# A fused attention and state-space block: B and C products in pairs, B and C rows replicated by DMA, and half of the C products on GpSimd

### What does this kernel compute?

```python
# layer 0: attention with a conditioned output
xn = layer_norm(x, norm_w, norm_b)
q, k, v = heads(xn @ q_w + q_b), heads(xn @ k_w + k_b), heads(xn @ v_w + v_b)   # 16 heads of 16
att = softmax(einsum('bnhl,bmhl->bnmh', q, k) + mask, axis=2)
y = einsum('bnmh,bmhl->bnhl', att, v)
h = layer_norm(y, sb_norm_w, sb_norm_b) * (1 + scale) + shift                   # from cond
x = x + silu(h) @ out_w + out_b
# layer 1: state-space layer, DI = 512 channels, N = 16 states
xn = layer_norm(x, ln_g, ln_b) * (1 + scale) + shift
x_in, z = split(xn @ in_proj_w.T)
u = silu(causal_conv4(x_in) + conv_b)
dt_r, B, C = split(u @ x_proj_w.T, [64, 80])
dt = softplus(dt_r @ dt_proj_w.T + dt_proj_b)
for t in range(64):
    h = h * exp(dt[t][:, None] * A) + (dt[t] * u[t])[:, None] * B[t][None, :]    # (512, 16) a sequence
    y[t] = einsum('bdn,bn->bd', h, C[t])
y = (y + u * D_param) * silu(z)
out = x + gate * (y @ out_proj_w.T)
```

### Which lines change?

- GpSimd makes the B products in pairs: one instruction for two units, into a `bu` ring of eight.
- C products are made in pairs too: of each quad the first two on GpSimd, the last two on VectorE. Before, GpSimd made one unit of a quad in 12 quads of 16, VectorE all others.
- B and C rows are written to DRAM (`bc_rows`) and come back replicated over 32 channels by DMA; the eight spreading matmuls and eight copies are gone. The order of partitions in a unit is now channel by state, and a chunk is loaded block by block with a semaphore for each block.
- Softplus is taken as max(x, 0) + ln(1 + exp(-|x|)); its bias comes in through a row of ones in `xd`. VectorE's cap is gone, and the product of step size and u goes from VectorE to GpSimd.
- Values are projected in two products of four sequences in place of four of two. The output bias comes in by a matmul in place of GpSimd's adds.
- The gated outputs of chunks 2 and 3 overwrite their gates (`zs`), and Z2 and Z3 are projected after the output projection. Places of side work in the engines' orders are shifted.

```diff
-BU_RING, HP_RING = 4, 8
+BU_RING, HP_RING = 8, 8
...
-        sel_bc, sel_b2 = sb("sel_bc", R + 2 * NS, 2 * NG, P), sb("sel_b2", P, P)
+        sel_b2 = sb("sel_b2", P, P)
...
-        pre, u2, zs, yz = sb("pre", P, 2, TOK), sb("u2", P, IC, TOK), sb("zs", P, IC, TOK), sb("yz", P, IC, TOK)
+        pre, u2, zs, yz01 = sb("pre", P, 2, TOK), sb("u2", P, IC, TOK), sb("zs", P, IC, TOK), sb("yz01", P, 2, TOK)
+        yz = [yz01[:, 0], yz01[:, 1], zs[:, 2], zs[:, 3]]
...
-            def load_chunk(c, tile):
-
-                src = staged[bass.ds(tile, 1), c].rearrange("o w (q d) t -> d (o w) q t", q=QD)
-                for w in range(2):
-                    for n in range(SG):
-                        sp.dma_start(rep4[SD * n:SD * n + SD, c % 2, w], src[:, w]).then_inc(rep_ready[c % 2], 16)
+            def load_chunk(c, tile, blocks=range(QD)):
+
+                src = staged[bass.ds(tile, 1), c].rearrange("o w (q d) t -> (o w) q d t", q=QD)
+                for q in blocks:
+                    for w in range(2):
+                        sp.dma_start(rep4[:, c % 2, w, q], src[w, q].unsqueeze(1).broadcast_to([SD, SG, TOK])).then_inc(rep_ready[c % 2][q], 16)
+
+            def save_bc(tile):
+                sp.dma_start(bc_rows[bass.ds(tile, 1)].rearrange("o n t -> (o n) t"), xd[R:R + 2 * NS]).then_inc(bc_saved, 16)
+
+            def load_rows(dst, tile, first, there):
+
+                rows = bc_rows[bass.ds(tile, 1), first:first + SG].rearrange("o n t -> (o n) t")
+                sp.dma_start(dst, rows.unsqueeze(0).broadcast_to([SD, SG, TOK])).then_inc(there, 16)
...
+                    load_chunk(0, next_tile, (0, 1))
+                    sp.wait_ge(bc_saved, bc_there)
+                    load_chunk(0, next_tile, (2, 3))
+                    sp.wait_ge(dtu_ready, dtu_there[3])
+                    store_chunk(3, next_tile)
+                    for g in range(NG):
+                        if work.scan:
+                            sp.wait_ge(bu_ready, b_used[g])
+                        load_b(g, next_tile)
+                        if not work.scan:
+                            load_c(g, next_tile)
+                        elif g < NG - 1:
+                            sp.wait_ge(ch_ready, c_used[g])
+                            sp.wait_ge(pool_ch, c_used[g])
+                            load_c(g, next_tile)
...
+                slots = bu[:, k % BU_RING:k % BU_RING + 2]
+                nc.gpsimd.tensor_tensor(slots, rep4[:, c % 2, 1, q:q + 2], b_rep[:, g].unsqueeze(1).broadcast_to([P, 2, TOK]), ALU.mult).then_inc(bu_ready, 1)
...
+                pool.wait_ge(scanned, i * UNITS + (n * QD + 2))
+                slots = hp[:, n * QD % HP_RING:n * QD % HP_RING + 2]
+                nc.gpsimd.tensor_tensor(slots, slots, c_rep[:, n % NG].unsqueeze(1).broadcast_to([P, 2, TOK]), ALU.mult).then_inc(pool_ch, 1)
+
+            def times_step(j, products, m):
+
+                products.taken(pool, f"DT{m}")
+                pool.wait_ge(u_ready, j * IC + (m + 1))
+                nc.gpsimd.tensor_tensor(stage[:, m % 2, 1], stage[:, m % 2, 0], u2[:, m], ALU.mult).then_inc(dtu_ready, 1)
...
-            def times_c(i, products, k):
-                if k % QD == 0 and k // QD in POOL_C:
-                    return
-                if k < NG * QD and k % QD < 2:
-                    products.taken(vec, f"C{k // QD}")
-                vec.wait_ge(scanned, i * UNITS + (k + 1))
-                slot = hp[:, k % HP_RING]
-                v.tensor_tensor(slot, slot, c_rep[:, k // QD % NG], ALU.mult).then_inc(ch_ready, 1)
+            def times_c(i, n):
+
+                k = n * QD + 2
+                if n < NG:
+                    vec.wait_ge(c_there[n], i * 16 + 16)
+                vec.wait_ge(scanned, i * UNITS + (k + 2))
+                slots = hp[:, k % HP_RING:k % HP_RING + 2]
+                v.tensor_tensor(slots, slots, c_rep[:, n % NG].unsqueeze(1).broadcast_to([P, 2, TOK]), ALU.mult).then_inc(ch_ready, 1)
```

More of the change, by code:

```diff
@@ L36 @@
 SP_CAP = 40.0
-BU_RING, HP_RING = 4, 8
+BU_RING, HP_RING = 8, 8
+QUADS = IC * NG
 FINISH_AT, STAGED_AT = 2, 3
-OUT_AT = (10, 15)
-SHIFT_AT = (2, 10, 17, 20, 34, 36, 44, 46)
-Y_AT = (30, 31, 59, 62)
+OUT_AT = (9, 13)
+SHIFT_AT = (2, 12, 17, 20, 34, 36, 43, 45)
+Y_AT = (30, 31, 57, 59)
 YS_AT, YM_AT, HS_AT = 0, 2, (8, 13)
 X1_AT, X1S_AT, X1M_AT = 16, 16, 17
-X_AT, XM_AT, MASK_AT = 23, 29, 51
-V_AT = (61, 61, 63, 63)
+X_AT, XM_AT, MASK_AT = 21, 24, 51
+V_AT = (60, 61)
 CONV_AT, SILU_AT = (27, 28, 31, 32), (29, 30, 33, 34)
[L52 to L56, removed]
+ZS_AT = (54, 55, 10, 11)
+STEP_AT = (40, 41, 48, 49)
+EXP_AT = (3, 14, 19, 22, 36, 39, 44, 46)
+TURNED_AT = (13, 19, 23, 28, 38, 42, 47, 50)
 YR_AT, YZ_AT = 2, (3, 3, 4, 4)
@@ L60 @@
 MIX_AT = (22, 22, 23, 23)
-XR_AT, XZ_AT, AFFINE_AT = 24, (29, 30, 33, 36), (55, 58)
-Q_AT, K_AT, C_AT = (60, 60), (60, 61), (0, 0, 2, 2)
+XR_AT, XZ_AT, AFFINE_AT = 21, (24, 24, 25, 25), (37, 38)
+Q_AT, K_AT = (50, 52), (57, 58)
 PRE_AT, THU_AT = (26, 27, 30, 31), (28, 29, 32, 34)
[L64 to L68, removed]
+KEEP_AT = (57, 58)
+THZ_AT = (53, 54, 9, 10)
+XD_AT, SP_AT = 38, (39, 40, 47, 48)
+DTU_AFTER = (11, 11, 13, 13)
 BEHIND = {
[2 rows of a table removed]
[2 rows of a table added]
     8: ("DT0", "T4", "DT1", "PV4", "T5"), 9: ("S6", "S7", "PV5", "DT2"), 10: ("T6", "DT3", "PV6"),
[2 rows of a table removed]
[1 row of a table added]
 }
-POOL_C = (0, 1, 2, 3, 4, 7, 9, 10, 11, 12, 13, 15)
 PARTS = {"XN": ("XN0", "XN1"), "YN": ("YN0", "YN1"), "O": ("O0", "O1"), "X": ("X0", "X1")}
 ORDER = tuple(p for names in BEHIND.values() for name in names for p in PARTS.get(name, (name,)))
-KINDS = {"scan": ("C", "Z2", "Z3"), "middle": ("YN", "O", "X0", "X1", "XD", "U", "Z0", "Z1", "DT", "B"), "attention": ("S", "T"), "ahead": ("XN", "Q", "K", "V")}
+KINDS = {"scan": ("Z2", "Z3"), "middle": ("YN", "O", "X0", "X1", "XD", "U", "Z0", "Z1", "DT"), "attention": ("S", "T"), "ahead": ("XN", "Q", "K", "V")}
 IN_TR = ("XD",) + tuple(f"T{pr}" for pr in range(PAIRS))
 def members(kinds, in_tr):
-    names = ("C0", "C1", "C2", "C3") + tuple(p for p in ORDER if p != "OUT" and p[:2] != "PV")
+    names = tuple(p for p in ORDER if p != "OUT" and p[:2] != "PV")
     own = [p for p in names if any(p == k or p.rstrip("01234567") == k for kind in kinds for k in KINDS[kind])]
@@ L225, in build @@
         pre_ready, u_ready = sem("pre_ready"), sem("u_ready")
-        cap_ready, sp_exp, sp_ready, dtu_ready = sem("cap_ready"), sem("sp_exp"), sem("sp_ready"), sem("dtu_ready")
+        sp_abs, sp_exp, sp_ready, dtu_ready = sem("sp_abs"), sem("sp_exp"), sem("sp_ready"), sem("dtu_ready")
         stage_sent = [sem("stage_sent0"), sem("stage_sent1")]
-        rep_ready = [sem("rep_ready0"), sem("rep_ready1")]
+        rep_ready = [[sem(f"rep_ready{half}{q}") for q in range(QD)] for half in range(2)]
+        bc_saved, b_there, c_there = sem("bc_saved"), [sem(f"b_there{g}") for g in range(NG)], [sem(f"c_there{g}") for g in range(NG)]
         da_ready, bu_ready = sem("da_ready"), sem("bu_ready")
@@ L354, in body @@
                 out_row, row, mid_row, next_row, first_row, first_sub = (known((i + k) * w) for k, w in ((-1, TOK), (0, TOK), (1, TOK), (2, TOK), (3, TOK), (3, SUB)))
-                next_seq, masks, saved = known((i + 2) * NB), known(i + 3), known(i * 16 + 32)
+                next_seq, masks, saved, quads_done = known((i + 2) * NB), known(i + 3), known(i * 16 + 32), known(i * QUADS)
                 this_tile, next_tile = known(i * 1), known(i + 1)
-                chunk_there = [known(i * IC + (IC + c + 1)) for c in range(IC)]
-                chunks_sent = known(i * 32 + 64)
+                dtu_there = [known(i * IC + (IC + c + 1)) for c in range(IC)]
+                bc_there = known(i * 16 + 32)
+                b_used = [known(i * (UNITS // 2) + 26 + 2 * g) for g in range(NG)]
+                c_used = [known(i * QUADS + 13 + g) for g in range(NG)]
                 if work.ahead:
@@ L363, in body @@
                     x1_there = known(work.front.taken_count("O1"))
+                    xd_there = known(work.tr.taken_count("XD"))
                 if work.ahead:
@@ L377, in body @@
                     load_chunk(1, this_tile)
+                    if work.tail:
+                        sp.wait_ge(ch_ready, quads_done)
+                        sp.wait_ge(pool_ch, quads_done)
+                        load_c(NG - 1, this_tile)
                 if work.tail:
@@ L397, in body @@
                     load_residual(next_row)
[L398 to L401, removed]
                 if work.scan:
@@ L405, in body @@
                 if work.middle:
-                    for c in range(2, IC):
-                        sp.wait_ge(dtu_ready, chunk_there[c])
+                    sp.wait_ge(t_emptied, xd_there)
+                    save_bc(next_tile)
+                    for c in range(3):
+                        sp.wait_ge(dtu_ready, dtu_there[c])
                         store_chunk(c, next_tile)
```

(115 more changed lines are left out.)

76 lines of the change are left out of this document (33 added, 43 removed), and 7 rows, old and new, of the table BEHIND.

### What does the profiler show before the change?

The page is one execution under the profiler, slowest core; times in us unless marked ns, Lnnn a source line. Parts: engine busy times, 40 slices in busy tenths (PEclk is TensorE's granted clock), DMA queues, the critical chain, the costliest instruction groups (busy, mean ns, idle before and its releaser), DMA issues.

```text
span 3165.1 us, 38458 instructions
## 1 busy us (share of the span) xinstructions
PE 2257.0 (71%) x10760; PEld 1013.2 (32%) x10760; DVE 2652.6 (84%) x3676; ACT 1601.0 (51%) x2836; POOL 1906.2 (60%) x1284
## 2 busy tenths in 40 slices
PE   3887686867868676686777768676786868766454
PEld 2443232333323333242333324233332333322121
DVE  2348979899797989979798897989989798998988
ACT  1456455455545546455554645555455554645432
POOL 0006666666656666655666666666665666667687
PEclk8888787877878778797877878887787877777765
DMA  4032222423313242323323322242331324233331
GB/s 125 8 95 53 63 51 68 107 60 86 80 47 73 60 107 67 80 59 70 77 60 86 87 62 51 69 105 60 86 80 47 73 60 105 62 80 80 79 74 33
DMA packets 167163, 227.63 MB, mean 72 GB/s; under 512 B 31264, under 2 KB 83520, under 8 KB 167040
## 3 DMA queue, kind: packets, MB, share of 16 engines
q1 hardware_dynamic: 167040, 226.41, 29.8%
HBM read 175.37 MB, written 50.99 MB: 72 GB/s over the span
## 4 chain that ended last, share of the span: by engine, by line
DVE 35%; PE 22%; issue 18%; POOL 11%; ACT 6%; DMA 4%; SPq 3%; DVEq 1%; ACTq 0%; POOLq 0%
DVE hp L837 15%; POOL bu L437 8%; DVE hp L846 6%; PE front L970 5%; DMA rep<-staged 4%; PE acc L1076 4%; PE front L1061 3%; DVE pre L804 3%; DVE u L813 2%; PE yb L1087 2%; PE front L983 2%; POOL hp L446 2%; ACT da L592 2%; SPq L335 2%; DVE stats L740 1%
## 5 line engine op out<-in xcount | busy, mean ns | idle before, releaser
L437 POOL TENSOR_TENSOR bu<-rep,b_rep 128x512 f32<-128x512 f32 x1024 | 1582.2, 1553 | 1055.0 <-DVE hp L837 781.4
L837 DVE TENSOR_TENSOR_SCAN hp<-da,bu 128x512 f32<-128x512 f32 x1024 | 1235.2, 1211 | 187.5 <-ACT da L592 165.7
L592 ACT ACTIVATE da<-rep,a_col 128x504 f32<-128x504 f32 x1024 | 695.5, 684 | 574.9 <-DVE hp L837 496.7
L1076 PE MATMUL acc<-hp,sel_red 128*32 128x512 f32 x2048 | 410.5, 886 | 379.9 <-DVE hp L846 379.8
L846 DVE TENSOR_TENSOR hp<-hp,c_rep 128x512 f32<-128x512 f32 x832 | 603.4, 726 | 0.4
L970 PE MATMUL front<-xm,w_in 128*128 128x512 f32 x512 | 312.7, 743 | 67.1 <-DVE prob L771 46.9
L998 PE MATMUL front<-mask_bias,sel_b 128*128 128x512 f32 x256 | 196.7, 860 | 164.0 <-DVE pre L804 94.0
L446 POOL TENSOR_TENSOR hp<-hp,c_rep 128x512 f32<-128x512 f32 x192 | 270.9, 1411 | 10.9 <-DVE hp L837 10.8
L1076 PEld LDWEIGHTS acc<-hp,sel_red 128*32 128x32 f32 x2048 | 47.6, 128 | 565.0 <-DVE hp L846 316.5
L1002 PEld LDWEIGHTS front<-kk,qh 32*64 32x64 f32 x2048 | 151.5, 172 | 140.3 <-issue 140.3
L1002 PE MATMUL front<-kk,qh 32*64 32x128 f32 x2048 | 192.7, 344 | 0.0
(11 more groups left out here) (111 smaller groups left out, 3156.4 us busy)
## 6 DMA issues: line engine op xcount, KB each, us to landing
rep<-staged SPq DMA_DIRECT2D x512, 256.0 KB, 6.6
staged<-stage SPq DMA_DIRECT2D x64, 512.0 KB, 2.9
xt<-in_x SPq DMA_DIRECT2D x16, 512.0 KB, 3.8
gate<-gate_rows SPq DMA_DIRECT2D x32, 256.0 KB, 4.0
xz<-in_x SPq DMA_DIRECT2D x16, 512.0 KB
x_rows<-xt SPq DMA_DIRECT2D x16, 512.0 KB, 4.8
x_keep<-x_rows SPq DMA_DIRECT2D x16, 512.0 KB, 4.6
out_x<-gate SPq DMA_DIRECT2D x16, 512.0 KB, 3.2
```

Source lines behind the costliest of these rows:

```text
L437: nc.gpsimd.tensor_tensor(bu[:, k % BU_RING], rep4[:, c % 2, 1, q], b_rep[:, g], ALU.mult).then_inc(bu_ready, 1)
L592: nc.scalar.activation(seqs(da[k % 2][:])[:, :, 1:T], seqs(rep4[:, c % 2, 0, q])[:, :, 1:T], ACT.Exp, scale=a_col[:, u:u + 1]).then_inc(da ...
L837: v.tensor_tensor_scan(hp[:, k % HP_RING], da[k % 2][:], bu[:, k % BU_RING], 0.0, ALU.mult, ALU.add).then_inc(scanned, 1)
L1076: ins = t.matmul(acc[SD * q:SD * q + SD], sel_red[:], hp[:, (n * QD + q) % HP_RING], start=False, stop=(n % NG == NG - 1), tile_position=( ...
```

### How fast was the old version?

| | |
|---|---|
| time, median of 3 runs | 3167.08 us (3166.49 to 3167.22) |
| span of the profiled execution | 3165.1 us |
| VectorE (DVE) busy | 2652.6 us, 84% |
| TensorE matmul (PE) busy | 2257.0 us, 71% |
| GpSimd (POOL) busy | 1906.2 us, 60% |
| ScalarE (ACT) busy | 1601.0 us, 51% |
| chain that ended last | DVE 35%, PE 22%, issue 18%, POOL 11%, ACT 6%, DMA 4% |
| moved by DMA | 227.63 MB, mean 72 GB/s |

### What was expected?

GpSimd, at about 149 us and 89 to 90% busy, was taken to bound a tile at 167 us; sixteen tiles saving 18.5 us each give 3167 - 296 = 2871 us, predicted as 2870 us, range 2750 to 3000.

### Faster or slower?

Change in run time: +2.4%.

The kernel after takes 3243.7 us (median, 3242.21 to 3248.85), the kernel before 3167.15 us in the same comparison: a ratio of 1.0237, interval 1.0222 to 1.0252. It is slower by 77 us (2.4%). The profiled execution's span is 3240.6 us.

A forecast was written before the change was run, and what follows sets the result against it.

The forecast's parts named there:

- GpSimd becomes the fullest engine, at 149 us of a tile, and 89 to 90% of it is used.: Steady tile: with 28 us more C products, GpSimd needs about 149 us, is 89 to 90% busy, so 167 us a tile.
- The ring of eight lets GpSimd run a quad ahead, so most waits for scans go.: GpSimd's order of B pair, B pair, C pair: running a quad ahead removes most waits for scans; no separate size given.
- VectorE falls by 22 us a tile to 142.: VectorE's busy time, from 164 us: C products 14 us less, step product to GpSimd, cap gone (about 3 us).
- GpSimd's products might go to 1.76 us each.: Rival: on-chip memory contention slows GpSimd's products from 1.55 us; tile 194 us, total 3300 us; chance of slower 0.07.
- Spreads and copies on TensorE and ScalarE go.: In each tile, eight spreads on TensorE (8 x 0.63 us) and their copies on ScalarE disappear; no separate saving given.

### Why was the prediction wrong?

The prediction was 2870 us (2750 to 3000) with a chance of 0.91 for faster; measured were 3243.7 us, slower by 2.4%.

**The main cause.** The rebuilt tile does take work off VectorE, and it is slower for two costs that the prediction's sum did not hold. One is the place of side work in ScalarE's fixed order: with the tanh of two gates (and VectorE's products behind them), three copies of transposed probabilities and the first norm's deviation (with the steps behind it) one or two units later, and nothing else changed, the kernel took 3083.0 us in place of 3243.7. The other is the length of GpSimd's instructions: with its B and C products cut into singles of 512 columns the kernel took 3116.8 us. With both it took 2960.0 us, 6.6% under the kernel before. Each of the two costs, 161 and 127 us, is larger than the whole loss of 77 us. The pairs on GpSimd came in with the change. Of the 161 us this is shown only for a part: with the gates of the last two chunks projected ahead of the first quad, as in the kernel before, the kernel took 3148.5 us, 95 us less (it left out the share of the first two chunks in the output). Two of the three moved copies stood at the same units in the kernel before, which was not run with later places.

**GpSimd becomes the fullest engine, at 149 us of a tile, and 89 to 90% of it is used.** This step failed, and it carries most of the error. GpSimd was busy 64% of the middle, 125 us of a tile of 194.4 us; VectorE was at 80%. The share of 89 to 90% came from no row, and a full engine sets the time only if nothing stands in front of it. Here VectorE waited 362.7 us in the middle (300 to 2960 us) for decay factors, against 148.8 us before, while ScalarE was itself about half busy: ScalarE stood in its order behind a tanh whose matmul was queued behind the output projection, behind copies of transposes not yet made (241.1 us of waits, 91.4 before), and behind statistics that VectorE had yet to make (183.7 us, 75.1 before). With the later places the last two fell to 67.4 and 85.9 us. The Trainium skill, "Perfetto Trace Analysis", section "Tensor Engine Instruction (MATMUL, LD_WEIGHTS)", says that VectorE, ScalarE and GpSimd work strictly in the order in which instructions were given. The trace agrees: VectorE stood 7.17 us for one tanh, and the scan queued behind it, whose decay factor was there at 1811.56 us, started at 1819.36.

**The ring of eight lets GpSimd run a quad ahead, so most waits for scans go.** This failed too. GpSimd's waits for scans ahead of B products fell from 742.8 to 143.3 us in the middle, but those ahead of its C products, which need the scans themselves, rose from 10.8 to 810.6 us. In sum they grew, from 754 to 954 us.

**VectorE falls by 22 us a tile to 142.** Right in sign, mis-sized: the profiled stretch has it at 80% of 194.4 us, 155 us. Most of the missing 13 us are time in which VectorE stands inside an instruction until GpSimd's ends. The C pairs were put at 23 us of a tile and took 29.9 (16 x 1.87 us, where an undisturbed one takes 1.20), the two sums of gate and residual took 4.7 us in place of 1.7, the two products for h 3.5 in place of 2.1: 11 us. The sum had taken the mean of the single products, 0.717 us, as if it were a property of the instruction. It was close to the undisturbed 0.67 us because only 56 of those 832 singles started with more than 0.4 us of a GpSimd instruction still to run; after the change 189 of 256 pairs did.

**GpSimd's products might go to 1.76 us each.** This was the prediction's strongest way to a slower kernel, with 194 us a tile. That the tile took 194.4 us is luck: it rested on GpSimd busy 175 us of a tile, and 125 were measured. GpSimd's products got faster, 1.27 us a unit in pairs in place of 1.55. Part of that is the pair itself (2.35 us undisturbed, two singles 2.52); the rest is that it waits less often for VectorE, and VectorE paid. With VectorE's C pairs cut into two singles, beside GpSimd's pairs, more of them met a GpSimd instruction (333 of 512), and the kernel took 3307.7 us, 64 us more.

**Spreads and copies on TensorE and ScalarE go.** This held. The border between two tiles, quads 15 and 0, went from 34.3 to 21.9 us, though no run shows which part of the change did it. That gain of 12 us a tile was given back by 19 us in the other quads.

**What stays open.** Which of the moved places brings how much is known only from where the quads became shorter (the Z tanh about 6 us a tile, the norm's deviation 4, one of the copies 3); they were not moved one by one. Between the 2960 us of the repaired kernel and the 2870 us forecast lie 252.7 us of waits for decay factors (300 to 2900 us); whether other places would take them away was not tried. In that kernel GpSimd is at 81% and VectorE at 85%, so GpSimd is not the fullest engine there either.

### What carries over to other kernels?

When engines with fixed orders hand work to each other, a busy-time sum is only a floor. For each side task that is moved, ask when its operand is ready (what stands ahead of it on the producing engine) and what stands behind it on the consuming one; moving a few of them by one or two units was worth 5% here. In this kernel longer instructions on GpSimd were cheap for GpSimd and dear for VectorE's instructions with two SBUF inputs: GpSimd's singles were worth 127 us, and VectorE's singles cost 64 us. So try GpSimd's short, and VectorE's conflicting ones few and long.

### What was not expected of the hardware?

- VectorE's products with both operands in SBUF were held until the end of a GpSimd instruction that was still running. All 189 C pairs of the kernel after that started with more than 0.4 us of a GpSimd instruction still to run ended 1.08 or 1.09 us behind its end. Sorted by how much of a GpSimd instruction was still to run, the C pairs of the kernel after took 1.20 us (none), 1.32 us (up to 0.4 us), 1.73 us (0.4 to 0.9), 2.26 us (0.9 to 1.6) and 3.03 us (more). Scans, which read `da` in PSUM and `bu` in SBUF, took 1.21 us in every class, and another product that reads one operand in PSUM was as little affected (gate and accumulator, 0.66 to 0.69 us in every class). The Trainium skill, "SBUF — State Buffer", section "SBUF: two separate sides", states such a lock, held for the whole instruction, for VectorE instructions with two SBUF inputs beside a GpSimd instruction that reads SBUF; the trace agrees.
- An instruction of GpSimd over 1024 columns takes 2.35 us undisturbed, two of 512 take 2 x 1.26 = 2.52 us. Cutting them cost GpSimd 16 us a tile in busy time (124.3 to 140.5 us, summed over eleven steady tiles) and yet gained 127 us.
- TensorE's granted clock in the middle went from 0.79 to 0.73, between its levels of 1.2 and 2.4 GHz, while TensorE was busy 67% in place of 73%; in the kernel with both repairs it was 0.78. A matmul that sums states took 904 ns in place of 886 on average. This was not tested by itself; the kernel with GpSimd's singles gained its 127 us at 0.74.
